# Hybrid block on one core: output projection and layer norm of finished tokens inside the last attention head, and one tile for the gate and up remainders

## The diff under test

In the steps of the last head, three of the four O units of the last pair are made as soon as their tokens have passed all heads (steps 4, 5 and 7 of the head); their statistics, their normalising and the turning of the first two normed groups ("N" units) follow in the same loop. The feed-forward's first product stands right behind the last value product. The fourth O unit and the last two N units are made between the feed-forward's first tiles (after tiles 0, 1 and 3). The last head's odd pairs of turned probabilities go to a value buffer that is free by then, so the wait of the weight load is on an earlier value product. Independently of this, in both feed-forwards the 48 remaining columns of gate and of up are stored as one weight tile of 112 columns (16 between them are zero), made by one product into one bank; the up part is read from partition 64 on.

```diff
--- before.py
+++ after.py
@@ -71,6 +72,8 @@
     NP = NH // 2
     SCALE = float(1.0 / np.sqrt(np.float32(DH)))
     assert R == P and NT == 8 and KD == 2 and CT == 4 and NB == 2 and NS == 16 and NLUT == 16
+    UP_AT, FULL = P // 2, (FM - 1) * P
+    assert GATE_UP == 2 * FULL + UP_AT + FREM and FREM <= UP_AT
     MW = [min(P, INTER - m * P) for m in range(FM)]
...
@@ -360,6 +362,12 @@
 
 
 
+
+        late_units = {4: [("O", NP - 1, 0)], 5: [("O", NP - 1, 1)], 6: [("N", 0)], 7: [("O", NP - 1, 2), ("N", 1)]}
+        last_units = {0: ("N", 2), 1: ("O", NP - 1, 3), 3: ("N", 3)}
+
+        def turned_home(s):
+            return v2[0] if s % 2 and s >= NH * NT // 2 - 4 else pT[s % 2]
 
         def step_units(n):
             h, i = divmod(n, NT)
@@ -372,19 +380,20 @@
                     units.append(("O", r - 1, t))
                 if st >= NT and r + 1 < NP:
                     units.append(("V", r + 1, t))
+            if h == NH - 1:
+                units += late_units.get(i, [])
             return units
 
         first_units = [("Q", a, c) for a in range(2) for c in range(NH)]
         first_units += [("K", 0, s) for s in range(NB)] + [("V", 0, t) for t in range(NT // 2)]
-        last_units = [("O", NP - 1, t) for t in range(NT // 2)]
         all_units = list(first_units)
         units_at = {}
         for n in range(NH * NT):
             units_at[n] = step_units(n)
             all_units += units_at[n]
-        all_units += last_units
+        all_units += last_units.values()
         unit_no = {u: k for k, u in enumerate(all_units)}
-        hi_no = {u: k for k, u in enumerate(u for u in all_units if u[0] in "KV")}
+        hi_no = {u: k for k, u in enumerate(u for u in all_units if u[0] in "KVN")}
         wq_chunk = lambda u: u[1] * 4 + u[2] // 4
 
...
@@ -459,7 +467,7 @@
         def load_ffn_weights(e, f):
             for i in range(2):
                 if f == 1 and i == 1:
-                    e.wait_ge(pv_made, NH * NT // 2)
+                    e.wait_ge(pv_made, NH * NT // 2 - 4)
                 e.dma_start(f32(wgu[i][:]), wgu_dram[i]).then_inc(ld["wgu"], 16)
             for i in range(2):
...
@@ -618,11 +626,14 @@
                 e.wait_ge(res1, (3, 4, 7, 8)[g])
             if g >= 2:
                 e.wait_ge(ln_lo, 4 * L + g - 1)
+            turn_tokens(e, psum[:, 6 + g % 2], g).then_inc(ln_turned, 1)
+
+        def turn_tokens(e, acc, g):
             for t in range(2):
                 for k in range(KD):
-                    mm = e.transpose(psum[:, 6 + g % 2, (2 * t + k) * P:(2 * t + k + 1) * P],
+                    mm = e.transpose(acc[:, (2 * t + k) * P:(2 * t + k + 1) * P],
                                      xn[:, 2 * g + t, k * P:(k + 1) * P], ident[:])
-            mm.then_inc(ln_turned, 1)
+            return mm
 
         def made_weight(e, b):
...
@@ -857,6 +868,11 @@
 
             return 6 + i % 2 if i < 4 else i
 
+        def up_made(k, m):
+            if m == FM - 1:
+                return psum[UP_AT:UP_AT + FREM, f_slot(k)]
+            return psum[:, f_slot(k) + 1]
+
         def f_slot(k):
 
@@ -869,11 +885,16 @@
                     e.wait_ge(ld["wgu"], 32 * (f + 1))
                 if k >= 3:
                     e.wait_ge(f_mult, Q * f + k - 2)
-                if m == 0:
+                if m == 0 and f == 0:
                     e.wait_ge(ln_lo, 4 * (2 * f + 1) + 2 * n + 2)
+                if m == 0 and f == 1:
+                    e.wait_ge(unit_done, unit_no[("N", 2 * n + 1)] + 1)
             for g in sides:
-                mm = product(e, psum[0:MW[m], f_slot(k) + g], [
-                    (cut(wgu, slice(None), kt, slice(g * INTER + m * P, g * INTER + m * P + MW[m])),
+                at, rows = (g * FULL + m * P, P) if m < FM - 1 else (2 * FULL, UP_AT + FREM)
+                if g and m == FM - 1:
+                    continue
+                mm = product(e, psum[0:rows, f_slot(k) + g], [
+                    (cut(wgu, slice(None), kt, slice(at, at + rows)),
                      cut(xnT, slice(None), kt, slice(n * BANK, (n + 1) * BANK))) for kt in range(KD)])
             if sides[-1] == 1:
                 mm.then_inc(gu_made, 1)
@@ -905,6 +926,8 @@
                     e.wait_ge(inner_f, HB + 2 * k)
                 if f == 1 or k >= 1:
                     gate_up(e, f, k)
+                if f == 1 and k in last_units:
+                    pe_unit(e, last_units[k])
                 if f == 0 and k == 0:
                     turn_inner(e, 6)
...
@@ -927,39 +950,47 @@
             for i in range(4, NT):
                 down(i, range(FM - 2, FM))
 
+        def pe_unit(e, u):
+            k = unit_no[u]
+            acc = psum[:, unit_bank(k)]
+            wait_unit_bank(e, k)
+            if u[0] == "N":
+                e.wait_ge(ln_xn, NT * 3 + 2 * u[1] + 2)
...
+                if a == NP - 1:
+                    e.wait_ge(oT_lo, 8 * a + 4 + b + 1)
+                elif b == 0:
+                    e.wait_ge(oT_lo, 8 * (a + 1))
...
@@ -1003,7 +1034,7 @@
                     e.wait_ge(unit_done, unit_no[("V", h // 2, NT // 2 - 1)] + 1)
                 wait_job_bank(e, s)
                 acc = psum[:, job_bank(s), 0:SLAB]
-                pT_pair = pT[s % 2]
+                pT_pair = turned_home(s)
                 vh = lambda j: cut(v2[h // 2 % 2], slice(None), j, slice((h % 2) * DH, (h % 2 + 1) * DH))
                 product(e, acc, [(vh(j), cut(pT_pair, slice(None), j, slice(None))) for j in range(i)], last=False)
                 mm = product(e, acc[:, P:SLAB], [(vh(i), cut(pT_pair, slice(None), i, slice(P, SLAB)))], first=False)
@@ -1024,12 +1055,6 @@
                 if n % 2 == 0 and n:
                     values(n - 1)
             values(NH * NT - 1)
-            for t, u in enumerate(last_units):
-                unit(u)
-                if t >= 2:
-                    turn_normed(e, 3, t - 2)
-            turn_normed(e, 3, 2)
-            turn_normed(e, 3, 3)
 
         @block.tensor
...
@@ -1291,6 +1315,8 @@
                                      scale=0.5).then_inc(f_tanhed, 1)
                 if k >= 1:
                     hid_high(e, f, k - 1)
+                if f == 1 and k in last_units:
+                    act_unit(e, last_units[k])
...
+        def act_unit(e, u):
+            if u[0] == "N":
+                e.wait_ge(unit_made, unit_no[u] + 1)
+                src, dst = normed_views(psum[:, unit_bank(unit_no[u])], u[1])
+                nc.scalar.activation(dst[0], src, ACT.Copy).then_inc(unit_hi, 1)
+                return
...
@@ -1670,10 +1693,16 @@
                 e.wait_ge(f_gated, Q * f + k + 1)
                 if k >= 2:
                     e.wait_ge(hid_lo, Q * f + k - 1)
-                nc.vector.tensor_tensor(f_prod[k % 2][0:w], f_gate[k % 2][0:w], psum[0:w, f_slot(k) + 1],
+                nc.vector.tensor_tensor(f_prod[k % 2][0:w], f_gate[k % 2][0:w], up_made(k, m),
                                         ALU.mult).then_inc(f_mult, 1)
                 if k >= 1:
                     hid_low(e, f, k - 1)
+                if f == 1 and k in last_units:
+                    dve_unit(e, last_units[k])
+                if f == 1 and k == 1:
+                    last_statistics(e, 3)
+                if f == 1 and k == 2:
+                    ln_normalise(e, 3, 3)
                 if k == FM + 1:
                     for i in range(4):
                         down(i)
...
+        def dve_unit(e, u):
+            k = unit_no[u]
+            acc = psum[:, unit_bank(k)]
+            if u[0] == "N":
+                e.wait_ge(unit_hi, hi_no[u] + 1)
+                src, dst = normed_views(acc, u[1])
+                nc.vector.tensor_tensor(dst[1], src, f32(dst[0]), ALU.subtract).then_inc(unit_done, 1)
+                return
...
@@ -1790,9 +1826,13 @@
                     value_lo(n - 1)
                 if n < NT:
                     nc.vector.tensor_tensor(res[:, n], res[:, n], bo_row[:], ALU.add).then_inc(bo_added, 1)
+                p = n - (NH - 1) * NT
+                if p in (4, 5, 7):
+                    last_statistics(e, (4, 5, 7).index(p))
+                if p in (5, 6):
+                    ln_normalise(e, 3, p - 5)
             value_lo(NH * NT - 1)
-            dve_layer_norm(e, 3, lambda i: (unit_done, unit_no[("O", NP - 1, i // 2)] + 1),
-                           lambda i: None if i % 2 else unit(("O", NP - 1, i // 2)))
+            ln_normalise(e, 3, 2)
 
         @block.vector
         def _(e):
@@ -1907,8 +1947,14 @@
                     split("wk", r + 1, st - 4)
                 if st in (6, 7) and r + 1 < NP:
                     split("wv", r + 1, st - 6)
-                if st in (12, 13):
+                if r + 1 < NP and st in (12, 13):
                     split("wo", r, st - 12)
+                if r + 1 == NP and st in (8, 9):
+                    split("wo", r, st - 8)
+                p = n - (NH - 1) * NT
+                if p in (4, 5, 7):
```

(138 more changed lines are left out.)

## The program it belongs to

```python
def _layernorm(x, axis=-1, eps=1e-05):
    m = jnp.mean(x, axis=axis, keepdims=True)
    v = jnp.var(x, axis=axis, keepdims=True)
    return (x - m) / jnp.sqrt(v + eps)
...
    out = jnp.einsum('bhts,bhsd->bhtd', weights, v)
    out = out.transpose(0, 2, 1, 3).reshape(b, t, h * dh)
    return out @ Wo + bo
...
    gate = _ghost_linear(x, gate_idx, lut)
    up = _ghost_linear(x, up_idx, lut)
    h = jax.nn.silu(gate) * up
    return _ghost_linear(h, down_idx, lut)
...
    x = x + attn_a(_layernorm(x))
    x = x + ffn(_layernorm(x))
    x = x + attn_b(_layernorm(x))
    x = x + ffn(_layernorm(x))
```

## The kernel as it stood

| | before |
|---|---|
| median of 3 runs | 893.28 us (893.13 to 893.89) |
| profiled execution, its own time | 894.44 us |
| span of the profile | 892.6 us |
| PE busy | 819.5 us, 92% |
| DVE busy | 656.9 us, 74% |
| ACT busy | 522.6 us, 59% |
| POOL busy | 463.8 us, 52% |
| chain that ended last | PE 61%, POOL 8%, DVE 6%, ACT 5%, issue 5% |

### Its profile

The page is one execution under the profiler, slowest core; times in us unless marked ns, Lnnn a source line. Parts: engine busy times, 40 slices in busy tenths (PEclk is TensorE's granted clock), DMA queues, the critical chain, the costliest instruction groups (busy, mean ns, idle before and its releaser), DMA issues.

```text
span 892.6 us, 16339 instructions
## 1 busy us (share of the span) xinstructions
PE 819.5 (92%) x6056; PEld 708.8 (79%) x6056; DVE 656.9 (74%) x1115; ACT 522.6 (59%) x993; POOL 463.8 (52%) x516
## 2 busy tenths in 40 slices
PE   5779779889789899997999999999999999997898
PEld 3557568668777678886989999999999989997677
DVE  6998999999997756557666667666667666675654
ACT  6567999999993221135655556555565655654222
POOL 4330689989993702516555465554555555532100
PEclk9999999999999999999999999999999999999999
DMA  7435541211110300581011110011111011201100
GB/s 246 160 123 160 183 155 48 66 49 48 48 36 1 118 24 25 185 322 30 19 37 48 36 49 29 8 49 36 49 36 37 13 36 48 76 1 63 65 24 25
DMA packets 29742, 62.77 MB, mean 70 GB/s; under 512 B 2688, under 2 KB 15776, under 8 KB 29152
## 3 DMA queue, kind: packets, MB, share of 16 engines
q1 hardware_dynamic: 29664, 61.72, 21.0%
HBM read 47.92 MB, written 13.80 MB: 69 GB/s over the span
## 4 chain that ended last, share of the span: by engine, by line
PE 61%; POOL 8%; DVE 6%; ACT 5%; issue 5%; POOLq 0%; ACTq 0%; DVEq 0%
PE psum L313 18%; PE psum L314 17%; PE psum L315 17%; POOL weighted L1977 7%; PE psum L994 6%; ACT decay L1215 2%; DVE neg_max L1749 1%; PE psum L981 1%; ACT probs L1337 1%; DVE oT_lo L1769 1%; ACT oT_hi L1354 1%; ACT scaledT L1234 1%; DVE hid_lo L1715 1%; DVE stats L1420 0%; DVE f_tanh L1667 0%
## 5 line engine op out<-in xcount | busy, mean ns | idle before, releaser
L1882 POOL TENSOR_SCALAR probs<-probs,row_inv 128x128 f32<-128x128 f32 (+7 forms) x128 | 96.4, 753 | 182.6 <-DVE row_inv L1755 182.5
L1977 POOL TENSOR_TENSOR weighted<-states,rows 128x512 f32<-128x512 f32 x128 | 155.2, 1248 | 7.6 <-DVE states L1608 5.7
L1348 ACT ACTIVATE pT_hi<-psum 128x512 fp32r<-128x512 f32 (+1 forms) x192 | 87.3, 490 | 100.7 <-PE psum L994 100.7
L1337 ACT ACTIVATE probs<-psum,neg_max 128x128 f32<-128x128 f32 (+7 forms) x128 | 95.1, 743 | 24.1 <-DVE neg_max L1749 19.9
L1763 DVE TENSOR_TENSOR pT_lo<-psum,pT_hi 128x512 fp32r<-128x512 f32 (+1 forms) x192 | 100.6, 552 | 11.3 <-ACT pT_hi L1348 10.1
L1749 DVE TENSOR_REDUCE neg_max<-psum 128x1 f32<-128x128 f32 (+7 forms) x128 | 95.6, 747 | 7.8 <-PE psum L981 7.3
L732 PE MATMUL psum<-ident,scaledT 128*128 128x128 f32 x496 | 80.4, 286 | 19.9 <-DVE states L1608 13.1
L1215 ACT ACTIVATE decay<-dt,aneg 128x512 f32<-128x512 f32 x124 | 88.5, 713 | 7.1 <-DVE states L1608 6.8
L994 PE MATMUL psum<-ident,probs 128*128 128x128 f32 x576 | 85.3, 275 | 6.6 <-DVE pT_lo L1763 5.8
L313 PE MATMUL psum<-pT_hi,v_hi 128*128 128x256 f32 x320 | 89.7, 280 | 1.6 <-DVE pT_lo L1763 1.6
L315 PE MATMUL psum<-pT_hi,v_lo 128*128 128x256 f32 x320 | 90.1, 282 | 0.0
(11 more groups left out here) (199 smaller groups left out, 2264.6 us busy)
## 6 DMA issues: line engine op xcount, KB each, us to landing
rows<-bc_dram SPq DMA_DIRECT2D x33, 256.0 KB, 3.2
xn<-q_dram SPq DMA_DIRECT2D x16, 512.0 KB, 4.5
idx<-in_indices SPq DMA_DIRECT2D x8, 688.0 KB, 4.4
wq_raw<-in_Wq SPq DMA_DIRECT2D x8, 512.0 KB, 3.9
q_dram<-qstage SPq DMA_DIRECT2D x1, 4096.0 KB, 13.4
q_dram<-qstage SPq DMA_DIRECT2D x1, 3072.0 KB, 12.6
wgu_hi<-wgu_dram SPq DMA_DIRECT2D x2, 1376.0 KB, 6.8
wgu_lo<-wgu_dram SPq DMA_DIRECT2D x2, 1376.0 KB, 8.8
```

Of the source, the lines that this page charges most:

```text
L1337: nc.scalar.activation(dst, src, ACT.Exp, bias=neg_max[:, h, i:i + 1], accum_out=row_sum[:, h, i:i + 1]).then_inc(exp_done, 1)
L1977: nc.gpsimd.tensor_tensor(weighted[c], state(j), rows[s % 3][:], ALU.mult).then_inc(weighed, 1)
```

## A guess before measuring

Around the change TensorE was taken to set the end, except in the seam between attention and feed-forward. Terms: -14.1 + 4 + 3.3 - 2.8 - 1.3 = -10.9 us, so 882.4 us, range 879.5 to 886.5.

## Measured

New time over old: 0.9938, so faster.

The changed kernel took 887.88 us (median of 4 runs, 887.37 to 888.74) beside 893.41 us for the kernel before: ratio 0.9938, 95% interval 0.9921 to 0.9956, so 5.5 us faster. The forecast was 882.4 us, or 10.9 us faster.

A forecast was written before the change was run, and what follows sets the result against it.

The forecast's parts named there:

- The seam: Between attention's last value product and the feed-forward's first product: the first follows directly, so 14.1 us go from the path.
- The delay of the last value product: In the last head: moved TensorE work and VectorE's work between the last softmax rows' links delay this product by 4 us.
- The work moved into the feed-forward: In the feed-forward: the fourth projection unit and two turned groups add 3.3 us to TensorE's queue.
- The half-speed matmuls behind the old pause: At the feed-forward's start: seven half-speed matmuls from 834.87 to 837.77 fall away with the pause, saving 1.3 us.
- The joined remainder: In the last feed-forward: saves 12 matmuls of 0.23 us, 2.8 us; the first feed-forward has some slack for it.
- The strongest way to the other side: Last rows and first feed-forward tiles: VectorE's moved work in series, TensorE waits, seam comes back whole, 895 us; no chance given.

## Review

### Why the direction was right and the time was not

The kernel became 5.5 us faster (887.88 against 893.41 us) because the feed-forward's products no longer wait for the projection and the layer norm of the last tokens: before, 13.8 us passed from the moment when ScalarE takes the last value product to the feed-forward's first product; after, that product starts 0.2 us ahead of that moment. That part alone makes the gain: with the two remainders multiplied apart as before and only the seam changed, the kernel took 0.9928 of the time before, 6.4 us less; with only the remainders joined it took 1.0003 (0.999 to 1.0016).

The seam, forecast to give 14.1 us back: right, 14.0 us. Between the last value product and the first product of the feed-forward nothing stands any more. From the last head's first exponential to the feed-forward's first gated product (VectorE's multiplication of gate and up) the time fell from 48.01 to 37.68 us, the later value product included. The forecast didn't name a third condition: the load of the low gate and up weights had to come earlier. Before, it was issued at 820.75 us, behind the last value product, and took 7.2 us to land; after, it is issued at 801.23 us. With the load still behind the value product, the first product could by an estimate from these 7.2 us not have started before some 7 us after it, so about half of the seam would have stayed. No run had the seam changed without it. The line of the kernel before (DMA issues, 800 to 893 us: KB, us from issue to landing):

```profile
wgu_lo<-wgu_dram SPq DMA_DIRECT2D x1, 1376.0 KB, 7.2
```

The delay of the last value product, forecast at 4 us: it was 5.0 us by the trace (from the last head's first exponential to the low part of that product, 28.96 us before and 33.99 after). The reason, VectorE's moved work between the links of the softmax chain, was right in part: without the layer norm's statistics and normalising 2.2 of the 5.0 us went. Most of these 2.2 us is a wait in TensorE's fixed order, which the sum had no term for: the first normed group is turned ahead of a value product, and TensorE stands 1.73 us for its normalising. With that group turned one step later and the same work, the stretch to the first gated product was 1.8 us shorter. In a second trace of the changed kernel the clock fell to half behind that same wait and the stretch was another 1.5 us longer.

The work moved into the feed-forward, forecast at 3.3 us: with the remainders apart, so that only this differs, the time from the first gated product to the end was 55.76 us against 52.30, 3.5 us. Right in size, in part by luck: with the layer norm's statistics and normalising left out, that stretch was 1.2 us shorter, so about a third of the 3.5 us is waiting that the forecast didn't count, while a turned group, counted at about 1 us, takes TensorE 0.4 us (from 817.46 us to the next product at 817.84). The half-speed matmuls behind the old pause, forecast at 1.3 us: from the feed-forward's first product to the first gated product 5.80 us before, 4.40 after, so 1.4 us. Right.

The joined remainder (gate and up's last 48 columns in one product), forecast to save 2.8 us, is the step that failed: "the joined remainder saves 12 matmuls of 0.23 us in the last feed-forward, 2.8 us, and the first feed-forward has some slack for it". It counted matmuls, and didn't ask what stands behind each remainder.

- In the last feed-forward the remainder of the first 512 tokens gave its 1.4 us. The second stands ahead of the down product, which needs the low part of a hidden tile; TensorE came 1.4 us sooner and waited 1.4 us for it. With the remainders apart this wait was gone, and from the down product to the end it took the same 13.0 us.
- In the first feed-forward the tile behind the remainder needs normed tokens that VectorE finishes at the same time as ever. The wait grew from 1.36 to 2.65 us, and behind the longer wait the granted clock was 0.83 in the stretch, with seven matmuls at the lower of the two levels. The second remainder gave nothing either: the wait behind it grew from 1.2 to 2.6 us. That feed-forward took 63.29 us in place of 62.36; with the remainders apart in it alone, 62.31. The four other traces with the joined tile there showed 63.30, 64.59, 64.86 and 67.46 us: 0.9 to 5.1 us lost. In the three longest the clock fell a second time, and in these three the stretch from the end of that feed-forward to the last head was 1.4 to 1.6 us shorter than in the other traces, so up to the last head the loss was 0.7 to 1.0 us in four of the five and 3.7 in one.

So the forecast's -2.8 us was -1.4 + 0.9 = -0.5 us by the first traces, and nothing that shows in the times. This with the 1.0 us on the value product and the smaller terms is what lies between the forecast's 10.9 us and the 7.1 us of the traces; the other 1.5 us or so lie between the traces and the medians. With these two terms put right the forecast would have been 885.7 us, inside its range of 879.5 to 886.5 us and still 2.2 us below the measured median. The sum held the joined remainder for certain: no term stood against it.

The strongest way to the other side, VectorE's moved work in series so that the seam comes back whole, did not come about: the delay of 5.0 us is a third of the 14.1 us.

The Trainium skill says in "TensorE: Matmul & The Clock Gate", section "Part 1: The HAM clock gate (the "warmup" mystery)", that the matmul clock has two states, half and full rate, set by how busy the engine has been, and that the number of slow matmuls at the start of a kernel differs from run to run. The traces agree on the two states: 0.42 and 0.23 us a step for 512 columns. They show a difference between executions in the middle of a kernel too: the same 1.73 us wait was followed by full speed in one execution and by half speed in another.

What stays open: the medians show 5.5 us of gain and the two first traces 7.1, since the traced executions lay on opposite sides of their medians; that the clock's falls, which differ between executions, put them there was not shown. The runs don't separate the changed kernel from the one with the remainders apart in the first feed-forward by their times (887.88 and 887.07 us, intervals that overlap); only the traces do. How the remaining 2.8 us of the value product's delay divide between TensorE's moved products and the residual sums was not tried.

### What to carry to other kernels

Before counting a removed matmul as time, read what the engine waits for behind it: where the next product needs another engine's result, the saving becomes a longer wait, and a longer wait can cost more than it saved, since the clock may fall behind it. When late work is put into an earlier loop, place each piece, on an engine that works in its program's order, where its operand is already there; one step later was worth 1.8 us here for the same work. And price a change of two parts by its parts: here one made the whole gain and the other none that the times show.

### What the runs showed of the hardware

In the stretches read here half clock came with pauses of TensorE of 1.7 to 2.9 us, and one fall made the stretch that it lay in 0.9 to 1.5 us longer. In the first feed-forward the pause of 2.6 to 2.9 us behind the first joined remainder came with it in all five traces that had it, and the pause of 1.3 to 1.4 us in the same place in none of the three others. The pause of 2.6 us behind the second joined remainder came with it in three of five traces (clock 0.83 in 330 to 340 us) and not in two (1.00). Whether it comes is not the same in each execution: at the start of the attention, where the changed kernel has the same waits in two traces (3.9 us in all for the low part of turned rows), the clock fell in the first and not in the second. From the end of stretch A to the last head's first exponential it took 449.5 to 449.6 us in the five traces, of all eight, with this fall, and 448.0 to 448.2 us in the three without it. Windows of the first trace of after, then of the second (the third number from the end is the granted clock):

```profile
415.00:420.00 5.00, 2.73 (x17) 2.63 (x16) 4.27 (x10) 3.36 (x8) 2.81 (x4) 0.79 0.00 0
420.00:425.00 5.00, 4.47 (x33) 4.16 (x32) 2.70 (x7) 2.09 (x6) 1.86 (x3) 0.87 0.51 155
```

```profile
415.00:420.00 5.00, 3.34 (x25) 2.76 (x23) 4.43 (x9) 2.59 (x7) 4.06 (x5) 1.00 0.00 0
420.00:425.00 5.00, 4.38 (x38) 4.37 (x39) 3.51 (x11) 3.25 (x8) 2.84 (x3) 1.00 0.02 4
```

So differences of 1 to 2 us between executions of one kernel can be the clock's, and a stretch of the trace with its granted clock beside it tells such effects better than the whole time.
